# New issue orders for a two-layer gated cross-attention kernel on one core

**Trace summary.** How to read it: one execution, slowest core, us unless ns; L and a number is a source line. 1 busy time by engine, 2 the same in 40 slices (tenths; PEclk the granted TensorE clock), 3 DMA queues, 4 the chain that set the end, 5 groups by cost and what they waited for, 6 DMA issues and landing times.

```text
span 237.8 us, 5110 instructions
## 1 busy us (share of the span) xinstructions
PE 227.3 (96%) x1658; PEld 167.4 (70%) x1658; DVE 192.7 (81%) x518; ACT 140.8 (59%) x313; POOL 132.9 (56%) x213
## 2 busy tenths in 40 slices
PE   7999979999999999999999999999988999999994
PEld 7886667878878867667567576666764757678883
DVE  6568599685778995998987999989799998784861
ACT  2779869674453258378278473793884269635420
POOL 5336799989998954623533428838630215755500
PEclk9999999999999999999999999999999999999999
DMA  6999899010000000000000000000010100101112
GB/s 216 382 430 367 229 394 386 4 44 0 3 0 1 3 0 3 1 3 1 0 4 0 0 3 3 1 0 4 0 47 0 41 6 1 48 0 44 44 47 88
DMA packets 6793, 16.93 MB, mean 71 GB/s; under 512 B 1008, under 2 KB 1008, under 8 KB 6000
## 3 DMA queue, kind: packets, MB, share of 16 engines
q1 hardware_dynamic: 6480, 16.60, 18.9%
q10 hardware_dynamic: 288, 0.01, 0.1%
HBM read 14.51 MB, written 2.10 MB: 70 GB/s over the span
## 4 chain that ended last, share of the span: by engine, by line
PE 70%; DVE 9%; POOL 6%; DMA 6%; issue 5%; SPq 2%; ACT 1%; ACTq 0%; POOLq 0%; DVEq 0%
PE bank L1552 37%; PE bank L1543 6%; PE bank L1694 6%; PE bank L1663 5%; PE bank L1681 5%; DMA PT<-in_lora_a 3%; PE bank L1708 3%; DMA gbias<-in_b_base 3%; DVE QM L1204 2%; PE bank L1614 2%; POOL rstd L413 2%; PE bank L1606 2%; PE bank L1686 2%; PE bank L1600 2%; PE bank L1568 1%
## 5 line engine op out<-in xcount | busy, mean ns | idle before, releaser
L716 ACT ACTIVATE PT<-bank 128x512 f32<-128x512 f32 x64 | 34.2, 598 | 27.8 <-PE bank L1686 27.8
L1184 DVE TENSOR_REDUCE NMHL<-bank 128x4 f32<-128x512 f32 x64 | 40.2, 679 | 2.7 <-PE bank L1663 2.2
L627 ACT ACTIVATE XN<-X,shift,rstd 128x512 f32<-128x512 f32 x32 | 26.0, 815 | 10.6 <-POOL shift L414 10.4
L1134 DVE SCALAR_TENSOR_TENSOR X<-bank,small,X 128x512 f32<-128x512 f32 x24 | 17.9, 744 | 12.2 <-PE bank L1552 12.0
L374 POOL TENSOR_TENSOR HT<-UT,HT 128x512 fp32r<-128x512 f32 x8 | 10.3, 1287 | 27.3 <-ACT HT L563 27.3
L425 POOL TENSOR_TENSOR X<-X,gbias 128x512 f32<-128x512 f32 x16 | 20.5, 1284 | 8.6 <-ACT XN L627 8.3
L1113 DVE BATCH_NORM_STATS2 stats<-X 128x6 f32<-128x512 f32 x32 | 21.9, 685 | 4.0 <-DMA X<-in_x 3.7
L1552 PE MATMUL bank<-wq_s,HT 128*128 128x512 f32 x96 | 24.6, 404 | 0.0
L1552 PE MATMUL bank<-wo_s,HT 128*128 128x512 f32 x96 | 24.4, 403 | 0.0
L1552 PE MATMUL bank<-w_s,H 128*128 128x512 f32 x96 | 24.3, 402 | 0.0
L1543 PEld LDWEIGHTS bank<-ident,XN 128*128 128x128 f32 x128 | 15.0, 141 | 10.4 <-issue 8.9
(11 more groups left out here) (150 smaller groups left out, 491.5 us busy)
## 6 DMA issues: line engine op xcount, KB each, us to landing
X<-in_x SPq DMA_DIRECT2D x8, 256.0 KB, 7.0
ct<-in_ctx_t SPq DMA_DIRECT2D x8, 256.0 KB, 7.0
C<-in_ctx SPq DMA_DIRECT2D x8, 256.0 KB, 5.4
out<-X SPq DMA_DIRECT2D x8, 256.0 KB, 2.0
PT<-in_lora_a SPq DMA_DIRECT2D x1, 1024.0 KB, 7.7
w_raw<-in_w SPq DMA_DIRECT2D x1, 1024.0 KB, 10.2
PT<-in_lora_b SPq DMA_DIRECT2D x1, 1024.0 KB, 12.1
wq_raw<-in_wq SPq DMA_DIRECT2D x1, 1024.0 KB, 13.9
```

Of the source, the lines that this page charges most:

```text
L627: act.activation(XN[:, n % XNBUF], X[:, s], ACT.Identity, bias=shift[:, layer, s], scale=rstd[:, layer, s]).then_inc(xn_ready[layer], 1)
L716: act.activation(PT[:, 2 * (n % TILES) + n // TILES], bank_of(f"S2_{s}_{n}")[:], ACT.Exp).then_inc(on["exp1_done"], 1)
L1134: dve.scalar_tensor_tensor(out=X[:, s], in0=y, scalar=scale, in1=X[:, s], op0=ALU.mult, op1=ALU.add).then_inc(resid_done[layer], 1)
L1184: dve.tensor_reduce(NMHL[:, s % 2, gp, :, 0, 2 * m:2 * m + 2].rearrange("p g r -> p r g"), bank_of(f"S1_{s}_{n}")[:].rearrange("p (r g t) ...
```

**Timings so far.**

| | us |
|---|---|
| median of 3 runs | 238.66 (238.58 to 239.71) |
| the profiled execution's own time | 239.64 |
| its span, first to last instruction | 237.8 |
| PE busy | 227.3 (96%) |
| DVE busy | 192.7 (81%) |
| ACT busy | 140.8 (59%) |
| POOL busy | 132.9 (56%) |
| granted TensorE clock | 1.00 |

**Reference program.**

```python
def _layernorm(x, axis=-1, eps=1e-05): ...
# x: (8, 128, 512) float32; ctx_4096: (8, 128, 512) float32
x = x + jnp.tanh(g_xattn[0]) * _L0_xattn_ref(ctx_4096, ctx_4096, _layernorm(x, axis=-1))
x = x + jnp.tanh(g_ffn[0]) * _L0_ffn_ref(_layernorm(x, axis=-1), L0_ffn_gate, L0_ffn_kernel, ...)
x = x + jnp.tanh(g_xattn[1]) * _L1_xattn_ref(_layernorm(x, axis=-1), ctx_4096, ctx_4096, itok, Wq, Wk, Wv, Wo)
x = x + jnp.tanh(g_ffn[1]) * _L1_ffn_ref(_layernorm(x, axis=-1), W_base, b_base, W_gate, W_thr, b_thr, A, B)
```

**Patch.** The lists of calls of GpSimd, ScalarE, VectorE and TensorE are put in another order, and with them the order in which banks, normalized inputs and the operand ring are handed out. No call is added or dropped, and no load is changed in content or order. The early part of TensorE's list, a middle part and the matching early part of GpSimd's list:

```diff
             warm_up(26)
             keys_values(0)
+            normalized(0, 0)
             keys_values(1)
-            normalized(0, 0)
             keys_on_rows(0)
+            scores0(0)
             lora_a_effective(0)
-            scores0(0)
+            keys_values(2)
+            normalized(0, 1)
             keys_on_rows(1)
-            keys_values(2)
+            context0(0)
+            shared_product()
             lora_a_effective(1)
-            normalized(0, 1)
-            shared_product()
+            scores0(1)
+            lora_b_effective(0)
+            normalized(0, 2)
             lora_a_effective(2)
-            scores0(1)
-            context0(0)
-            normalized(0, 2)
-            lora_b_effective(0)
+            lora_b_effective(1)
+            context0(1)
             scores0(2)
...
             ffn0(4)
             ffn0_lora(4)
+            scores_less_max(0, 0)
             scores_for_max(1, 1)
-            scores_less_max(0, 0)
...
             scores_less_max(4, 1)
-            queries_to_rows(6)
-            experts_down(0)
-            keys_on_rows(6)
-            queries(7)
             values(4, 0)
             max_on_rows(5)
+            experts_down(1)
+            queries_to_rows(6)
+            queries(7)
             experts_on_rows(0)
-            normalized(3, 1)
+            values(4, 1)
+            scores_less_max(5, 0)
...
             normalized(3, 4)
             values(7, 1)
+            experts_on_rows(3)
             experts_down(4)
-            attention_out(6)
+            base(3)
             normalized(3, 5)
-            experts_on_rows(3)
-            base(3)
             experts_up(3)
+            attention_out(7)
             experts_on_rows(4)
-            attention_out(7)
```

```diff
             w0_low(0)
             w0_low(1)
+            ln_scale(1, 0)
             w0_low(2)
+            ln_scale(0, 3)
             w0_low(3)
-            ln_scale(1, 0)
-            ln_scale(0, 3)
+            ln_scale(1, 1)
             bias_by_gate(0)
+            wq_low(0)
+            k_add(3)
+            ln_scale(0, 4)
             add_bias(1, 0)
-            ln_scale(0, 4)
-            ln_scale(1, 1)
-            k_add(3)
-            wq_low(0)
```

More of the change, by code:

```diff
@@ new lines @@
+FFN0_1 XT_0_5 XT_1_3 SIM_5 XT_0_6 CTX0_4 XT_2_0 AX_1 SIM_6 XT_0_7 Q_0 XT_2_1 CTX0_5 SIM_7 CTX0_6 FFN0_2 CTX0_7 QN_0
+Q_1 S1_0_0 S1_0_1 S1_0_2 S1_0_3 XT_1_4 XT_2_2 FFN0_3 XT_1_5 S1_0_4 S1_0_5 S1_0_6 S1_0_7 QN_1 Q_2 XT_2_3 AX_2 MT_0
+S1_1_0 S1_1_1 S1_1_2 S1_1_3 FFN0_4 S2_0_0 S2_0_1 S2_0_2 S2_0_3 S1_1_4 S1_1_5 S1_1_6 S1_1_7 XT_1_6 FFN0_5 XT_1_7 PV_0_0
+S2_0_4 S2_0_5 S2_0_6 S2_0_7 KT_2 QN_2 Q_3 MT_1 KV_5 S1_2_0 S1_2_1 S1_2_2 S1_2_3 AX_3 S2_1_0 S2_1_1 S2_1_2 S2_1_3
+PV_0_1 S1_2_4 S1_2_5 S1_2_6 S1_2_7 XT_2_4 FFN0_6 S2_1_4 S2_1_5 S2_1_6 S2_1_7 KT_3 QN_3 Q_4 MT_2 PV_1_0 S1_3_0 S1_3_1
@@ L488, in _ @@
             ln_scale(2, 1)
-            wo_low(0)
-            wo_low(1)
+            wq_low(3)
             ln_scale(1, 4)
+            add_bias(1, 3)
+            add_bias(1, 4)
             wo_low(2)
+            wo_low(3)
+            rotate_queries(0)
             ln_scale(1, 5)
[L494 to L497, removed]
+            ln_scale(1, 6)
             ln_scale(2, 2)
-            ln_scale(1, 6)
+            bias_by_gate(1)
+            ln_scale(1, 7)
+            rotate_queries(1)
             add_bias(1, 5)
-            rotate_queries(1)
-            ln_scale(1, 7)
             ln_scale(2, 3)
             add_bias(1, 6)
+            w_base_low(0)
+            rotate_queries(2)
+            w_base_low(1)
             w_base_low(2)
             w_base_low(3)
-            wo_low(3)
-            bias_by_gate(1)
-            rotate_queries(2)
+            ln_scale(2, 4)
             add_bias(1, 7)
-            ln_scale(2, 4)
             ln_scale(2, 5)
@@ L523, in _ @@
             outputs_lo(2)
+            k_add(7)
             ln_scale(3, 0)
@@ L526, in _ @@
             add_bias(3, 0)
-            k_add(7)
+            expert_operand_lo(0)
             ln_scale(3, 1)
-            expert_operand_lo(0)
             add_bias(3, 1)
             outputs_lo(3)
+            expert_operand_lo(1)
             ln_scale(3, 2)
+            add_bias(3, 2)
             rotate_queries(7)
-            expert_operand_lo(1)
-            add_bias(3, 2)
             expert_operand_lo(2)
@@ L541, in _ @@
             ln_scale(3, 4)
+            outputs_lo(6)
+            ln_scale(3, 5)
             expert_operand_lo(3)
             add_bias(3, 4)
-            outputs_lo(6)
-            ln_scale(3, 5)
+            expert_operand_lo(4)
             add_bias(3, 5)
-            expert_operand_lo(4)
             outputs_lo(7)
+            ln_scale(3, 6)
             expert_operand_lo(5)
-            ln_scale(3, 6)
             add_bias(3, 6)
@@ L741, in _ @@
             gates_tanh()
+            xt0_copy(0)
+            key_blocks(0)
             value_heads(0)
-            xt0_copy(0)
+            key_blocks_signed(0)
             value_heads(1)
-            key_blocks(0)
-            key_blocks_signed(0)
             normalize(0, 1)
+            aeff_high(0)
+            exp0(0)
             key_blocks(1)
-            exp0(0)
-            aeff_high(0)
-            aeff_high(1)
+            normalize(0, 2)
             value_heads(2)
             xt0_copy(1)
-            normalize(0, 2)
             w0_high(0)
-            aeff_high(2)
+            aeff_high(1)
             w0_high(1)
             w0_high(2)
+            beff_high(0)
+            w0_high(3)
             exp0(1)
-            w0_high(3)
+            aeff_high(2)
             xt0_copy(2)
+            normalize(1, 0)
+            beff_high(1)
             wq_high(0)
[L763 to L770, removed]
             normalize(0, 3)
             hi_of_transposed("XT1", 0)
-            beff_high(1)
+            aeff_high(3)
+            exp0(2)
             xt0_copy(3)
+            normalize(1, 1)
+            wq_high(1)
+            value_heads(3)
+            wq_high(2)
+            hi_of_transposed("XT1", 1)
+            wq_high(3)
             normalize(0, 4)
-            normalize(1, 1)
-            xt0_copy(4)
             exp0(3)
             wo_high(0)
+            value_heads(4)
+            w_base_high(0)
+            w_base_high(1)
+            experts_b_high()
+            axt_high(0)
+            axt_high(1)
+            w_base_high(2)
+            w_base_high(3)
+            normalize(1, 2)
+            xt0_copy(4)
             wo_high(1)
-            hi_of_transposed("XT1", 1)
             wo_high(2)
             wo_high(3)
+            hi_of_transposed("XT1", 2)
             exp0(4)
[L785 to L792, removed]
             normalize(0, 5)
             normalize(1, 3)
-            hi_of_transposed("XT1", 2)
-            w_base_high(3)
             xt0_copy(5)
@@ L800, in _ @@
             normalize(2, 0)
-            normalize(0, 7)
+            xt0_copy(6)
             exp0(5)
             hi_of_transposed("XT2", 0)
-            xt0_copy(6)
+            normalize(0, 7)
             axt_high(2)
@@ L808, in _ @@
             normalize(1, 4)
+            exp0(6)
+            xt0_copy(7)
             queries_copy(0)
             hi_of_transposed("XT2", 1)
-            xt0_copy(7)
-            exp0(6)
+            exp0(7)
             queries_hi(0)
             queries_of_group(0, 0)
+            queries_of_group(0, 1)
+            normalize(2, 2)
+            queries_copy(1)
             hi_of_transposed("XT1", 4)
-            queries_of_group(0, 1)
-            exp0(7)
+            hi_of_transposed("XT2", 2)
             normalize(1, 5)
-            queries_copy(1)
-            normalize(2, 2)
-            hi_of_transposed("XT2", 2)
+            hi_of_transposed("XT1", 5)
             normalize(1, 6)
-            hi_of_transposed("XT1", 5)
             queries_hi(1)
@@ L830, in _ @@
             probabilities(0, 0)
+            probabilities(0, 1)
+            probabilities(0, 2)
+            hi_of_transposed("XT1", 6)
             normalize(1, 7)
-            hi_of_transposed("XT1", 6)
-            probabilities(0, 1)
+            probabilities(0, 3)
             queries_of_group(1, 0)
-            probabilities(0, 2)
-            probabilities(0, 3)
+            normalize(2, 4)
             hi_of_transposed("XT1", 7)
-            normalize(2, 4)
+            key_blocks(2)
             probabilities(0, 4)
             queries_hi(2)
+            queries_of_group(1, 1)
             probabilities(0, 5)
             probabilities(0, 6)
+            queries_copy(3)
             probabilities(0, 7)
-            queries_of_group(1, 1)
-            queries_copy(3)
             key_blocks_signed(1)
-            key_blocks(2)
+            value_heads(5)
             axt_high(6)
             axt_high(7)
-            value_heads(5)
             probabilities(1, 0)
@@ L853, in _ @@
             probabilities(1, 2)
+            queries_of_group(2, 0)
```

(220 more changed lines are left out.)

138 lines of the change are left out of this document (58 added, 80 removed).

**Estimate beforehand.** The prediction took TensorE to bound the kernel and summed 238.7 - 1.2 (sooner loads) - 0.4 (tail) + 0.2 (new waits) = 237.3 us, range 234.8 to 239.6 us.

**Outcome.** The edit saved 1.3% of the run time.

The changed kernel takes 236.18 us (median of 6 runs, 234.46 to 236.54), the kernel before 239.19 us in the runs beside it (238.41 to 239.98). The ratio is 0.9866, 95% interval 0.9838 to 0.9894: 3.2 us less, 2.5 to 3.9. The profiled execution took 236.02 us and spans 234.2 us, against 237.8 us before. These two traces lie 3.6 us apart, a little more than the repeated times, since the profiled execution of the kernel before (239.64 us) was one of its longer ones.

What follows compares the result with a forecast made beforehand.

Steps and rivals of the forecast that it cites:

- TensorE bounds the kernel: Whole kernel: TensorE works in 227.3 of 237.8 us, so the change can only win or lose its starved time, about 10.5 us.
- about 3 us aside before the first product: Start of the kernel: about as much starved time as the some 3 us after the last product, out of the change's reach.
- the context product of sequence 0, issued sooner: Early: put ahead of the shared and two LoRA products, it lets loads leave some 2 us sooner, recovering 1.2 us.
- the idle time from 30 to 60 us: TensorE's 1.9 us of idle time there, of which the sooner loads were to recover 1.2 us.
- the tail: Late, 203 to 212 us: independent products interleaved where the chain runs over VectorE's softmax and expert gates, worth 0.4 us.
- 0.2 us of new waits: Middle of the kernel: new waits that cost 0.2 us against the gains.
- the scores less their maximum, moved ahead: Sequence 0's stand ahead of the second half of sequence 1's scores, similarly at sequences 4 and 5; stalls of 0.8 us.
- The slow side of the forecast: Two or three new stalls of 0.8 us in the middle and no early gain: 240.5 us; chance of slower 0.19.

**Why the prediction was right, and where its sum was not.**

The forecast was 237.3 us, 1.4 us less than before; measured were 236.18 us, 3.2 us less by the ratio. The direction was right and the time lies in the range, but the gain was more than twice the forecast; the range of 234.8 to 239.6 us was wide enough for that.

The cause of the 3.2 us is time in which TensorE was starved. The 1658 matmuls are the same, and of the 3.6 us between the two traces 1.8 us are idle time of TensorE (10.5 us before, 8.7 us after), 0.6 us is the sooner start of the first product, which is chance (6.41 to 7.11 us in ten traces, whatever the order), and 1.2 us are gaps hidden inside its busy time. Two stretches give the gain. The orders up to about 115 us alone took 237.67 us (ratio 0.9938, 0.9915 to 0.9962), so they are worth 1.5 us. The orders behind it alone took 236.42 us (ratio 0.9898, 0.9878 to 0.9919), worth 2.4 us by the times; by the traces, the time from the start of the scores of sequence 4, near 130 us, to the last instruction fell from 103.33 to 101.40 us, by 1.93 us. The sum, 3.9 us, is a little over the measured 3.2 us and within the intervals of the three.

1. **That TensorE bounds the kernel, so that a new order can only win its idle time and the gaps hidden in its busy time.** Right. TensorE's share of the chain that ended last rose from 70% to 84%. The prediction set about 3 us aside before the first product; the trace has 1.51 us of idle time there. That changed nothing in its sum.

2. **That the context product of sequence 0, issued sooner, lets the loads leave some 2 us sooner, worth 1.2 us.** The size may be right, the way to it is not. The load left 5.1 us sooner (16.35 against 21.43 us), and the bias load behind it landed 2.8 us sooner (25.6 against 28.4 us), since it now took 8.4 us in place of 6.1 us. With the loads held back to where they left before, the changed kernel took 236.90 us, about 1.0 us more, with 0.2 to 1.8 us possible. GpSimd had only one more scaling, not two, ahead of its wait for the bias, and it no longer waited there. But the prediction named the place of the gain, the idle time from 30 to 60 us, and that stayed: 1.90 us before, 1.82 us in the changed kernel. It is another wait now. VectorE stands 2.98 us for the load of the sixth input, and the low part of an operand that TensorE needs for its LoRA product is queued behind that in VectorE's list.

   The traces don't show a lead ahead of that place either. The second feed-forward product, with the same calls ahead of it, starts at 41.80 us in place of 42.81 us, but in four more traces of the old early order it starts at 41.27 to 41.77 us. With the new order and the loads held back it starts at 42.67 us. So in the traces the sooner loads keep the new order from losing time there, and bring no lead over the old one. What repeats lies behind it: from this product to the scores of sequence 4 the old order took 88.18 to 88.78 us in four traces, the new one 87.88 us in two. A part of that goes with the wait for probabilities near 52 us (0.45 us before, gone after): the new orders from about 50 to 115 us alone took 238.57 us (ratio 0.9977, 0.9959 to 0.9995), 0.6 us less, and 88.22 us for this piece in their trace.

3. **That moving this product ahead on TensorE is what sends the loads off sooner, and that this brings the gain.** The first half is right, the second was too simple. Moved alone, with its bank, the product brought nothing (ratio 1.0007, 0.9988 to 1.0025), although the load left 3.3 us sooner, for VectorE emptied the product's bank only behind four other calls and TensorE stood 1.23 us for it. In the change the calls of VectorE moved with it.

4. **That the tail is worth 0.4 us, between 203 and 212 us.** This is the mis-sized term, and the main one: 1.9 us were won behind the start of the scores of sequence 4, 1.05 us of it from 131 to 183 us and 0.86 us behind. The prediction read only the chain after 200 us. It left out the waits near 175 us, which stood as 0.57 us and 0.18 us in the trace with some tenths hidden about them. There VectorE took a residual that waited 0.96 us for TensorE's product, and only then the expert gates that TensorE wanted next. In the kernel before:

```profile
166.91 1.21 PE L1708 MATMUL bank<-ag_s,HF 128*128 128x138 f32 x8
...
172.09 0.75 DVE L1134 SCALAR_TENSOR_TENSOR X<-bank,small,X 128x512 f32<-128x512 f32 x1 [0.96 <-PE bank L1552]
...
174.80 0.30 PE L1543 MATMUL bank<-ident,hgs 128*128 128x128 f32 x1 [0.57 <-DVE hgs L1245]
```

   In the changed kernel TensorE issues the expert product of sequence 1 at 155.67 us, not at 166.91 us, VectorE's gates are done at 167.1 us, and their transposition at 170.08 us has no wait:

```profile
155.67 1.11 PE L1707 MATMUL bank<-ag_s,HF 128*128 128x138 f32 x8
...
170.08 0.27 PE L1542 MATMUL bank<-ident,hgs 128*128 128x128 f32 x1
```

   That the 1.05 us are made in that stretch was shown: with the new orders from about 115 to 200 us alone, the piece from the scores of sequence 4 to those of sequence 7 ran 1.02 us faster, and the kernel lost more than that where the old order resumed. Which of the moved calls in it are needed was not isolated, and the 0.86 us behind were not tried by themselves.

5. **That 0.2 us of new waits come in the middle, and that the scores less their maximum, moved ahead, might cost 0.8 us apiece.** Nearly right: the wait of 0.40 us near 85 us for VectorE is as long as before, and one of 0.15 us near 118 us is new. The slow side of the forecast did not come about in the change, but stalls of its size and more are within reach by other moves: two calls moved on VectorE alone cost 3.3 us, and a change from new orders back to old ones near 200 us cost 2.5 us in the trace.

What stays open is the exact share of the front. The times give 0.9 to 2.0 us; its traces scatter by 1.5 us with the same order, and the waits for DMA in them differ from one to the next.

**What to carry to other kernels.**

In a kernel of fixed lists that share banks, price a move by asking of each engine what stands behind the moved call, and which bank or buffer it empties: a call that fills a bank sooner can gain nothing if the call that empties it stays put (here the load behind it left 3.3 us sooner and the time stayed the same). Add up the small idle pieces over the whole span, with those of half a microsecond and the hidden tenths about them, and not only along the end of the chain; over half of the late gain (1.05 of 1.91 us) lay ahead of the stretch that the prediction had read. To find where a reorder gains, cut the lists at places where all engines have issued the same calls, and time the same calls in both traces: the stretch behind the loads repeated within 0.06 us, the stretch under the loads did not repeat within 1 us. Before a lead between two traces is explained, look whether a third trace with the old order has it too; the 1.0 us at 42 us here was such a lead. A new order can also lose at the seam to an old one, so a spliced kernel that is slower does not show that its stretch is.

**What the runs showed of the hardware.**

The granted clock of TensorE fell from full speed (2.4 GHz) to half (1.2 GHz) in the kernel with two calls moved on VectorE, while TensorE stood for 2.19 us, from 171.97 to 174.16 us: it was 0.50 from 174 to 176 us and 0.69 in the next 2 us. The 24 short matmuls behind the wait took 1.65 us in place of 0.98 us, and four transpositions after them 1.06 us in place of 0.63 us, so the wait cost at least 1.1 us more than itself, which the prediction's slow case left out. After 1.82 us of idle time near 34 us in the changed kernel the clock stayed at 1.00, and so it did after 1.10 us near 215 us in the kernel with the two moved calls.

The Trainium skill, page "TensorE: Matmul & The Clock Gate", Part 1, says that the throttled state is the default and that activity releases it. The trace with the 2.19 us wait agrees in that the clock fell while TensorE stood and was back at 1.00 from 178 us, after it had worked again; no trace here shows the default at the start, where the clock is 1.00 from the first slice on.

The same kernel shows what this can do to a time. Its execution at a mean granted clock of 1.00 took 240.80 us, the four at 0.990 to 0.993 took 241.77 to 242.79 us, and the sixth, at 0.561, took 366.06 us. No trace of that one was kept, so that the long wait brought it about is not shown; no execution of any other kernel had a mean granted clock under 0.991. In the kernel with the new orders from about 115 to 200 us alone, with a wait of 1.76 us near 198 us that kept 1.00 in its trace, three executions with a mean granted clock of 0.998 or 1.00 took 239.5 to 240.8 us, and six with 0.991 to 0.993 took 241.2 to 243.2 us.
